# Edge counts of a graph network, built from narrow one-hot rows for 25 destinations at a time

## The chip, the cores and the metric

One NeuronCore of a Trainium2 chip runs the whole program. Its engines work side by side: TensorE (PE in the profile, with its weight loads as PEld), VectorE (DVE), ScalarE (ACT), GpSimd (POOL) and SyncE (SP), which only issues DMAs. They wait for each other by semaphores. TensorE writes its products to PSUM, eight banks of 512 fp32 columns, called `B[0]` to `B[7]` here. The metric is the time of one execution on the device, in microseconds.

## What is computed

Two layers of a graph network with attention and feed-forward parts on 1,250 nodes of 512 features. The part at issue is the mean over neighbours, which both layers use. From the reference's inputs:

```python
src = jnp.concatenate([_s, _d, _loop])     # 41,250 edges
dst = jnp.concatenate([_d, _s, _loop])
_o = jnp.argsort(dst, stable=True)
src = src[_o]
dst = dst[_o]                              # sorted by destination
```

A layer adds the features of all sources of a destination's edges (`jax.ops.segment_sum(x[src], dst, n)`) and divides by the number of edges of that destination, at least 1. The kernel writes this as a product: it counts for every pair of nodes how many edges run from source s to destination d, keeps the counts as a 1,250 x 1,250 matrix `AT` in fp16, and multiplies the features by it.

## The kernel before, in words

All engines run programs written out by hand, in the order in which they stand in the file; no planner moves anything. `Own` and `Banks` are bookkeeping for semaphores: `own.step` makes VectorE wait for its own instruction before the next, `bk.filled` waits until TensorE has filled a bank, `bk.acquire` until a bank has been emptied. Nodes go in ten tiles of 125 (`NT`, `TP`). fp32 values are kept as a high and a low fp16 part, and a product of two such values takes three passes (`PASSES`).

The stages in question, in order of time:

- Layer norm, keys (`mix_k`), and then the edge lists: six transposes on TensorE (L1003) turn them into `SRC` and `DST` with 128 edges (a chunk) in each column, and VectorE prepares them (L1377 to L1386). 323 chunks hold the 41,250 edges.
- Queries (L1012 to L1032, L1389 to L1420): VectorE shifts, sums and scales each softmax, ScalarE takes exponentials, TensorE transposes. GpSimd adds a bias to the keys at L548 meanwhile. Values (L1034, L1444), context (L1038), and the product that is added to `X` (L1477).
- A plan: for each of the ten tiles of destinations the first chunk and the number of segments of 18 chunks (`SEG`), found with a reduction over partitions on GpSimd (L553), read by each engine into registers (`plan`, L335). Here it is two segments a tile, 20 in all.
- The counts (L1068, L1490, L756, L562): for each chunk a one-hot row of the destination within its tile, 128 wide, six at once (`ONEHOT_D`, L1501), and one of the source, 626 wide (`ONEHOT_S`). Two sources share a column, the second with the value 4096. VectorE makes three of four source rows (L1504), ScalarE the fourth in two instructions (L767, L770). TensorE multiplies them, 2 x 314 columns a chunk (L1078). After each segment ScalarE turns the sums into integers (L750), VectorE takes them apart (L1487, L1488), and GpSimd adds them up (L571). After each tile TensorE transposes the ten blocks (L1060), ScalarE writes the high part and VectorE the low part of `AT` (L743, L379).
- The degrees: a column of ones in the source row counts each destination's edges; VectorE spreads their reciprocals over a diagonal (L1518) and TensorE over all partitions (L1090), once for each layer, the second time in the middle of the transposes of `ln2_T` (L1164 to L1166). SP stores the low part of the counts, 3,052 KB, to memory (L418).
- The mean, `neighbours` (L1105): 240 products of about 416 columns. VectorE multiplies by the reciprocal degrees (L1539). Its first run is `agg0`, its second `agg1`. Rounds of three banks; bank 0 is used again after six groups of 20 products.
- GpSimd adds BETA to `X` in ten instructions (L558) as soon as the attention has been added to `X`.

## Time and profile before

| | us |
|---|---|
| three timed runs | 1447.76, 1444.25, 1447.54 |
| their median | 1447.54 |
| span of the profiled execution, first instruction to last | 1444.7 |
| median less span | 2.84 |
| TensorE busy (matmul) | 1071.2 (74%) |
| VectorE busy | 784.6 (54%) |
| ScalarE busy | 471.2 (33%) |
| GpSimd busy | 417.0 (29%) |

The profile gives no other time of the profiled execution than its span, so what lies around it can only be read as the 2.84 us by which the median of the timed runs is longer. A busy share is an average over stages: VectorE is the engine that is hardly ever idle during the counts, and is mostly idle in the feed-forward part.

### The profile page before, as it was taken

What the parts mean: (1) busy time and instruction counts of PE and PEld (TensorE: products, weight loads), DVE (VectorE), ACT (ScalarE), POOL (GpSimd) and SP (SyncE); (2) the same over time, 40 slices, a digit from 0 to 9 for tenths busy, and PEclk for the clock granted to TensorE, in tenths of its full rate; (3) what the DMA queues carried; (4) which work ended last, traced back from release to release, by engine and by line L of the source; (5) the groups of instructions that cost most, each with busy time, mean ns of one, the idle gap of its engine ahead of it and who ended that gap; (6) DMA issues with size and microseconds to landing.
All of it is one profiled execution on the core that took longest, in us unless ns stands there. A gap on an engine that the chain in (4) does not pass through costs nothing.

```text
span 1444.7 us, 18526 instructions
## 1 busy us (share of the span) xinstructions
PE 1071.2 (74%) x5660; PEld 657.1 (45%) x5660; DVE 784.6 (54%) x1284; ACT 471.2 (33%) x717; POOL 417.0 (29%) x249
## 2 busy tenths in 40 slices
PE   1978766666658886599999979999879712887830
PEld 1545633333334453245555645555576511555520
DVE  4395489999983366255541254130545551566633
ACT  1434056666651202154430032123212101444510
POOL 2462044343440000244420064130000243243433
PEclk9998968888778998799999989999989755899975
DMA  4300000000002000821110001010000026677545
GB/s 133 107 30 22 23 0 1 1 0 1 1 1 87 22 0 0 305 66 44 47 56 5 0 1 59 30 59 0 29 1 1 30 74 165 176 216 227 178 113 154
DMA packets 62154, 89.01 MB, mean 62 GB/s; under 512 B 9905, under 2 KB 30005, under 8 KB 61967
## 3 DMA queue, kind: packets, MB, share of 16 engines
q1 hardware_dynamic: 53132, 77.92, 17.3%
q0 software_dynamic: 8960, 10.29, 2.7%
q8 instruction: 36, 0.59, 0.2%
q14 instruction: 26, 0.21, 0.1%
HBM read 56.90 MB, written 31.25 MB: 61 GB/s over the span
## 4 chain that ended last, share of the span: by engine, by line
PE 53%; DVE 16%; issue 13%; ACT 7%; DMA 5%; POOL 3%; DVEq 1%; ACTq 0%; SPq 0%; POOLq 0%
PE PS L954 33%; PE PS L1105 6%; PE PS L1078 5%; DVE ONEHOT_S L1504 3%; DMA GATHER<-slots_out,GIDX 2%; PE PS L1235 2%; PE PS L1128 2%; POOL slots_in L641 2%; DMA STG<-in_L_mix_WkT_dram 2%; DVE XET L1802 1%; ACT AWAY L767 1%; ACT W L900 1%; ACT ONEHOT_S L770 1%; DVE QW L1402 1%; ACT XET L913 1%
## 5 line engine op out<-in xcount | busy, mean ns | idle before, releaser
L1078 PE MATMUL PS<-ONEHOT_S,ONEHOT_D 128*128 128x314 f16 x720 | 150.9, 369 | 87.1 <-DVE ONEHOT_S L1504 70.4
L954 PE MATMUL PS<-XT,GU 128*128 128x416 f16 (+1 forms) x792 | 145.6, 343 | 13.9 <-POOL WD L592 13.9
L1078 PEld LDWEIGHTS PS<-ONEHOT_S,ONEHOT_D 128*128 128x128 f16 x720 | 75.6, 116 | 161.1 <-issue 65.8
L954 PE MATMUL PS<-W,XT 128*125 128x512 f16 x600 | 138.9, 392 | 7.7 <-DVE XN L1568 4.7
L1504 DVE TENSOR_SCALAR ONEHOT_S<-IOTA_S,SRC,SRCV 128x626 f16<-128x626 f16 x280 | 140.4, 561 | 0.2 <-PE PS L1078 0.2
L954 PEld LDWEIGHTS PS<-XT,GU 128*128 128x128 f16 x792 | 77.7, 98 | 86.8 <-issue 28.4
L954 PEld LDWEIGHTS PS<-W,XT 128*125 (+1 forms) x600 | 84.7, 142 | 60.7 <-issue 16.7
L571 POOL TENSOR_TENSOR ACCI<-ACCI,LH 125x1256 int32<-125x1256 int32 x20 | 64.6, 3228 | 135.1 <-DVE LH L1488 135.1
L630 POOL TENSOR_TENSOR W<-STG,W 128x2048 f16<-128x2048 f32 x16 | 65.3, 4083 | 113.9 <-ACT W L900 113.9
L586 POOL TENSOR_TENSOR QUANT<-TERN,QUANT 128x1536 f32<-128x1536 f16 x11 | 34.4, 3125 | 209.3 <-DVE TERN L1557 209.3
L1105 PE MATMUL PS<-AT,XK 125*128 125x416 f16 (+1 forms) x480 | 87.2, 344 | 4.2 <-issue 4.2
L533 POOL TENSOR_TENSOR W<-STG,W 128x2048 f16<-128x2048 f32 x11 | 44.8, 4074 | 144.9 <-ACT W L666 144.9
L954 PE MATMUL PS<-XET,W 128*128 128x312 f16 x384 | 64.1, 333 | 28.9 <-DVE XET L1802 28.9
L767 ACT ACTIVATE AWAY<-IOTA_S,SRCB,SRCV 128x626 f32<-128x626 f16 x80 | 72.7, 909 | 36.7 <-PE PS L1078 32.9
L1807 DVE TENSOR_TENSOR HH<-HTMP,HH 128x624 f16<-128x624 f32 x16 | 43.2, 2702 | 66.3 <-ACT HH L923 66.3
L954 PE MATMUL PS<-XT,W 128*128 128x416 f16 (+1 forms) x432 | 78.1, 339 | 0.0
L954 PE MATMUL PS<-WD,HT 128*125 128x512 f16 x330 | 73.1, 385 | 2.6 <-DVE HT L1604 2.6
L1105 PEld LDWEIGHTS PS<-AT,XK 125*128 x480 | 47.1, 98 | 43.8 <-issue 6.7
L770 ACT ACTIVATE ONEHOT_S<-AWAY,VALUES 128x626 f16<-128x626 f32 x80 | 65.3, 817 | 2.6
L1501 DVE TENSOR_TENSOR ONEHOT_D<-IOTA_D,DREL 128x768 f16<-128x768 f16 x60 | 61.3, 1022 | 8.0 <-DVE DREL L1492 4.4
L954 PEld LDWEIGHTS PS<-XET,W 128*128 128x128 f16 x384 | 40.8, 109 | 53.8 <-issue 35.0
L954 PE MATMUL PS<-W,HH 128*104 128x512 f16 x288 | 64.6, 379 | 0.0
(270 smaller groups left out, 1753.6 us busy)
## 6 DMA issues: line engine op xcount, KB each, us to landing
STG<-in_L_ffn_w_dram SPq DMA_DIRECT2D x32, 512.0 KB, 4.6
slots_in<-ZERO SPq DMA_DIRECT2D x1, 9984.0 KB, 29.8
XE<-slots_in SPq DMA_DIRECT2D x16, 624.0 KB
slots_out<-EO SPq DMA_DIRECT2D x16, 624.0 KB
STG<-in_L_mix_w_qkv_dram SPq DMA_DIRECT2D x3, 1024.0 KB, 5.2
counts_low_kept<-AT SPq DMA_DIRECT2D x1, 3051.8 KB
STG<-in_L_ffn_w_gateT_dram SPq DMA_DIRECT2D x11, 256.0 KB, 3.0
STG<-in_L_ffn_w_upT_dram SPq DMA_DIRECT2D x11, 256.0 KB, 3.4
```

Of the source, the lines that this page charges most:

```text
L533: g.tensor_tensor(w[:, 1, :], STG[stage_slot(n)][:, :], w[:, 0, :], ALU.subtract)\
L571: g.tensor_tensor(acc[:, :, :], acc[:, :, :], LH[:, :, :], ALU.add).then_inc(acc_added, 1)
L586: g.tensor_tensor(QUANT[:, par, :, :], TERN[:, :, :], QUANT[:, par, :, :], ALU.mult)\
L630: g.tensor_tensor(W[e % 3][:, 1, :], STG[(e + NU + 1) % 2][:, :], W[e % 3][:, 0, :], ALU.subtract)\
L767: s.activation(AWAY[:, :], IOTA_S[:, :], ACT.Abs, bias=SRCB[:, ds(first + j, 1)], scale=SRCV[:, ds(first + j, 1)])\
L770: s.activation(ONEHOT_S[:, j % RING, 0:ONE_COL], AWAY[:, :], ACT.Relu, bias=VALUES[:, j:j + 1], scale=-1.0)\
L954: last = te.matmul(dst, a, b, start=(n == 0), stop=(n == len(pairs) - 1))
L1078: last = te.matmul(PS[:, ds((before + i) % 2 * 2 + (4 + h), 1), 0:HW].rearrange("p a c -> p (a c)"), ONEHOT_D[:, j // BATCH, j % BATCH, :] ...
L1105: ins = te.matmul(B[3 * u + c][:, 0:n], XK[:, pa, sb, ds(i * 256 + 128 * u, 128)], AT[:, pb, sb, lo:lo + n], start=first and sb == 0, stop ...
L1501: v.tensor_tensor(ONEHOT_D[:, j // BATCH, :, :], IOTA_D[:, :].unsqueeze(1).to_broadcast([128, BATCH, 128]), DREL[:, T % 2, ds(first + j, B ...
L1504: v.tensor_scalar(ONEHOT_S[:, j % RING, 0:ONE_COL], IOTA_S[:, :], SRC[:, ds(first + j, 1)], SRCV[:, ds(first + j, 1)], ALU.is_equal, ALU.m ...
L1807: v.tensor_tensor(HH[:, par, 1, :, :].rearrange("p m c -> p (m c)"), HTMP[:, par, :], HH[:, par, 0, :, :].rearrange("p m c -> p (m c)"), A ...
```

## The change

The destinations are taken in 50 windows of 25. A window is given 8 chunks of 128 edges, counted from the first chunk that isn't wholly below it; these are fixed numbers, so no engine reads a plan into registers. For each chunk VectorE makes two rows: one of the source within its tile of 125, 128 wide (`OHS`), and one of tile of source and destination together, 250 wide and padded to 252 (`OHC`). TensorE multiplies them, 250 columns a chunk, and adds up a window's 8 chunks in one bank, where they stand as `AT` wants them: no transposes, no integers, no second high or low part. ScalarE alone copies each bank to `AT`. GpSimd has no part in it, and ScalarE makes no one-hot rows.

The chunks are chosen by products: flags of chunks wholly below a window are added up over partitions (`plan_first`), compared with chunk numbers (`SEL`), and the selected chunks are fetched by multiplying the edge lists by `SEL` (`plan_scalars`). These steps stand between the queries. A flag `FARI` says whether some window needs more than 8 chunks; if so, every engine goes through a second version that takes all 41 x 8 chunks for each window. The degrees are now sums over `AT`, 30 products with a matrix of ones (`deg0`), which stand on all partitions at once; VectorE takes their reciprocal, 1,250 wide. SP stores one row of them and reads it back, spread over the partitions, for the second layer. The low part of the counts is stored only where the flag is set.

The core of the diff:

```diff
-SEG = 18
...
+WIN, NW = 25, N // 25
+SEG = 8
+NSEG = ER // SEG + 1
+WC = WIN * NT
+WCP = WC + 2
+ROUND = 12582912.0
...
-        ONEHOT_S = at("ONEHOT_S", [128, RING, 2 * HW], F16, "XN")
...
+        OHS = at("OHS", [128, 2, SEG, 128], F16, "XN", 5024)
+        OHC = at("OHC", [128, 2, SEG, WCP], F16, "XN", 9120)
...
+            bk.after_products(sp, "down")
+            sp.wait_ge(degrees_stored, 16)
+            sp.dma_start(DG[:, :], degrees_kept.partition_broadcast(128)).then_inc(degrees_back, 16)
...
-            pool.wait_ge(lohi_local, 1)
-            g.partition_all_reduce(LOHIR[:, :, :].rearrange("p a t -> p (a t)"), LOHI[:, :, :].rearrange("p a t -> p (a t)"), 128,
...
-                    pool.wait_ge(lohi_ready, before + i + 4)
-                    pool.wait_ge(acc_added, before + i + 2)
-                    g.tensor_tensor(acc[:, :, :], acc[:, :, :], LH[:, :, :], ALU.add).then_inc(acc_added, 1)
...
+            for T in range(NW):
+                bk.filled(act, "counts", T % 2, T // 2)
+                s.activation(AT[:, 0, :, T * WIN:(T + 1) * WIN], B[T % 2][:TP, 0:WC].rearrange("p (s d) -> p s d", s=NT), ACT.Copy)\
+                    .then_inc(bank_free[T % 2], 1)
...
+            pe.wait_ge(chunks_below, 1)
+            bk.acquire(pe, "plan_first", 6, 0)
+            sum_products(B[6][:, 0:NW], [(ONES16[:, :], IND[:, gg, :]) for gg in range(3)]).then_inc(bank_full[6], 1)
...
+                if i == 1:
+                    pe.wait_ge(chunks_chosen, 1)
+                    for a in range(2):
+                        bk.acquire(pe, "plan_scalars", 6 + a, 0)
+                        sum_products(B[6 + a][:, 0:NW * SEG], [(IDX16[:, a, gg, :], SEL[:, gg, :]) for gg in range(3)])\
+                            .then_inc(bank_full[6 + a], 1)
...
+            pe.wait_ge(outside_ready, 1)
+            bk.acquire(pe, "plan_flag", 6, 0)
+            te.matmul(B[6][:, 0:1], ONES[:, :], RED[:, 2, 0:1], start=True, stop=True).then_inc(bank_full[6], 1)
...
+            for T in range(NW):
+                pe.wait_ge(onehot_ready, T + 1)
+                bk.acquire(pe, "counts", T % 2, T // 2)
+                sum_products(B[T % 2][:TP, 0:WC], [(OHS[:, T % 2, j, 0:TP], OHC[:, T % 2, j, 0:WC]) for j in range(SEG)])\
+                    .then_inc(bank_full[T % 2], 1)
+            far = far_flag(pe)
+            bk.after_evacuation(pe, "counts")
+            with pe.If(far == 1):
...
+            for c, (lo, n) in enumerate(CHUNKS):
+                b = DEG_BANKS[c]
+                bk.acquire(pe, "deg0", b, 0)
+                for sb in range(NT - 1):
+                    te.matmul(B[b][:, 0:n], ONES16[:TP, :], AT[:, 0, sb, lo:lo + n], start=(sb == 0), stop=False, skip_group_check=True)
+                with pe.If(far == 1):
+                    for sb in range(NT):
+                        te.matmul(B[b][:, 0:n], ONES16[:TP, :], AT[:, 1, sb, lo:lo + n], start=False, stop=False, skip_group_check=True)
+                te.matmul(B[b][:, 0:n], ONES16[:TP, :], AT[:, 0, NT - 1, lo:lo + n], start=False, stop=True, skip_group_check=True)\
+                    .then_inc(bank_full[b], 1)
...
-            normed_T("ln2_T", 2 * NT, XN2, range(NT // 2))
-            degrees("deg1", 1)
-            normed_T("ln2_T", 2 * NT, XN2, range(NT // 2, NT))
+            normed_T("ln2_T", 2 * NT, XN2)
...
+            dve.wait_ge(edges_float, 1)
+            own.mark(v.tensor_reduce(RED[:, 0, :], IDX16[:, 1, :, :], AX.X, ALU.max))
+            own.step(v.tensor_scalar(TMP[:, :, :], IDX16[:, 1, :, :], 0.0, 2.0 * N, ALU.is_lt, ALU.mult))
+            own.step(v.tensor_tensor(TMP[:, :, :], TMP[:, :, :], IDX16[:, 1, :, :], ALU.add))
+            own.mark(v.tensor_reduce(RED[:, 1, :], TMP[:, :, :], AX.X, ALU.min))
+            own.step(v.tensor_scalar(RED[:, 2, :], RED[:, 0, :], 0.0, 4.0 * N, ALU.is_lt, ALU.mult))
+            own.step(v.tensor_tensor(RED[:, 0, :], RED[:, 0, :], RED[:, 2, :], ALU.add))
+            v.tensor_tensor(IND[:, :, :], by_window(THR[:, :]), by_group(RED[:, 0, :]), ALU.is_gt).then_inc(chunks_below, 1)
...
+                for gg in range(3):
+                    last = v.tensor_scalar(SEL[:, gg, :], LOJ[:, :, :].rearrange("p t j -> p (t j)"), CHUNK[:, gg:gg + 1], None, ALU.is_equal)
...
+                step.step(v.tensor_scalar(SBLK[:, :], B[6][:, 0:NW * SEG], -(TP - 1) / 2, 1 / TP, ALU.add, ALU.mult))
+                step.step(v.tensor_scalar(SBLK[:, :], SBLK[:, :], ROUND, None, ALU.add))
+                step.step(v.tensor_scalar(SBLK[:, :], SBLK[:, :], -ROUND, None, ALU.add))
+                step.mark(v.scalar_tensor_tensor(SLO[:, :], SBLK[:, :], -float(TP), B[6][:, 0:NW * SEG], ALU.mult, ALU.add))
+                step.step(v.scalar_tensor_tensor(COMB[:, :], B[7][:, 0:NW * SEG], float(NT), SBLK[:, :], ALU.mult, ALU.add))
...
+            bk.filled(dve, "plan_first", 6, 0)
+            own.step(v.tensor_tensor(LOJ[:, :, :], B[6][:, 0:NW].unsqueeze(2).to_broadcast([128, NW, SEG]),
+                                     STEP[:, :].unsqueeze(1).to_broadcast([128, NW, SEG]), ALU.add))
+            choose(own, chunks_chosen)
+            own.mark(v.scalar_tensor_tensor(OVL[:, :, :], by_window(THR[:, :]), WIN - 0.5, by_group(RED[:, 1, :]), ALU.add, ALU.is_gt))
+            own.step(v.tensor_scalar(OUTSIDE[:, 1, :, :], IND[:, :, :], -1.0, 1.0, ALU.mult, ALU.add))
+            own.mark(v.tensor_tensor(OVL[:, :, :], OVL[:, :, :], OUTSIDE[:, 1, :, :], ALU.mult))
+            v.tensor_tensor(OUTSIDE[:, 0, :, :], by_group(CHUNK[:, :]), by_window(B[6][:, 0:NW]), ALU.subtract).then_inc(bank_free[6], 1)
+            bk.after_evacuation(dve, "plan_first")
+            own.step(v.tensor_scalar(OUTSIDE[:, 1, :, :], OUTSIDE[:, 0, :, :], SEG - 0.5, None, ALU.is_gt))
+            own.step(v.tensor_scalar(OUTSIDE[:, 0, :, :], OUTSIDE[:, 0, :, :], -0.5, None, ALU.is_lt))
+            own.step(v.tensor_tensor(OUTSIDE[:, 0, :, :], OUTSIDE[:, 0, :, :], OUTSIDE[:, 1, :, :], ALU.add))
+            own.step(v.tensor_tensor(OUTSIDE[:, 0, :, :], OUTSIDE[:, 0, :, :], OVL[:, :, :], ALU.mult))
+            v.tensor_reduce(RED[:, 2, 0:1], OUTSIDE[:, 0, :, :].rearrange("p g t -> p (g t)"), AX.X, ALU.add).then_inc(outside_ready, 1)
...
-                        v.tensor_scalar(ONEHOT_S[:, j % RING, 0:ONE_COL], IOTA_S[:, :], SRC[:, ds(first + j, 1)],
-                                        SRCV[:, ds(first + j, 1)], ALU.is_equal, ALU.mult).then_inc(onehot_ready, 1)
...
+            for T in range(NW):
                 if T >= 2:
...
+                    bk.filled(dve, "counts", T % 2, T // 2 - 1)
+                for j in range(SEG):
+                    c = T * SEG + j
+                    v.tensor_scalar(OHS[:, T % 2, j, :], IOTA_S[:, :], SLO[:, c:c + 1], None, ALU.is_equal)
+                    last = v.tensor_scalar(OHC[:, T % 2, j, :], IOTA_C[:, :], float(WC * T), COMB[:, c:c + 1], ALU.add, ALU.is_equal)
+                last.then_inc(onehot_ready, 1)
+
+            far = far_flag(dve)
+            with dve.If(far == 1):
...
+            for b, (lo, n) in zip(DEG_BANKS, CHUNKS):
+                bk.filled(dve, "deg0", b, 0)
+                v.tensor_scalar(DG[:, lo:lo + n], B[b][:, 0:n], 1.0, None, ALU.max).then_inc(bank_free[b], 1)
+            bk.after_evacuation(dve, "deg0")
+            v.reciprocal(DG[:, :], DG[:, :]).then_inc(degrees_ready, 1)
...
-            degrees("deg1", 1)
+            transposed_low("ln2_T", 2)
+            dve.wait_ge(degrees_back, 16)
```

What stands in a row on each engine, at three places. VectorE, from the keys' bias (`KDIAG`) to the second round of query shifts, before (`SRC`, `DST` are the edge lists, `QW` the queries):

```order
L1373 TENSOR_TENSOR KDIAG<-IDN,COL 128x512
L1377 COPY DST<-PS 128x384
L1379 COPY SRC<-PS 128x384
L1380 TENSOR_SCALAR SRCV<-PS 128x384
L1382 TENSOR_SCALAR SRCV<-SRCV 128x384
L1384 TENSOR_SCALAR TMP<-SRC 128x384
L1385 TENSOR_TENSOR SRC<-SRC,TMP 128x384
L1386 SCALAR_TENSOR_TENSOR SRCB<-SRC,SRCV 128x384
L1396 SCALAR_TENSOR_TENSOR QW<-PS,BC 125x512 x2
L1399 TENSOR_REDUCE SM_140<-QW 125x8 x2
L1402 TENSOR_TENSOR QW<-QW,SM_140 125x512 x2
L1396 SCALAR_TENSOR_TENSOR QW<-PS,BC 125x512 x2
```

The same stretch of VectorE now, from the first round of query shifts on:

```order
L1348 TENSOR_TENSOR QW<-QW,SM_133 125x512 x2
L1353 TENSOR_TENSOR LOJ<-PS,STEP 128x400
L1322 TENSOR_SCALAR SEL<-LOJ,CHUNK 128x400 x3
L1356 SCALAR_TENSOR_TENSOR OVL<-THR,RED 128x150
L1357 TENSOR_SCALAR OUTSIDE<-IND 128x150
L1358 TENSOR_TENSOR OVL<-OVL,OUTSIDE 128x150
L1359 TENSOR_TENSOR OUTSIDE<-CHUNK,PS 128x150
L1361 TENSOR_SCALAR OUTSIDE<-OUTSIDE 128x150
L1362 TENSOR_SCALAR OUTSIDE<-OUTSIDE 128x150
L1363 TENSOR_TENSOR OUTSIDE<-OUTSIDE 128x150
L1364 TENSOR_TENSOR OUTSIDE<-OUTSIDE,OVL 128x150
L1365 TENSOR_REDUCE RED<-OUTSIDE 128x1
```

Seven instructions on the edge lists before the first round have become seven others of about that size, and thirteen new ones stand between the first and the second round.

TensorE, from the last transposes of the counts to the first layer's mean, before (`DIAG` holds the reciprocal degrees):

```order
L1078 MATMUL PS<-ONEHOT_S,ONEHOT_D 128x314 x2
L1070 REGISTER_ALU
L1070 COMPARE_AND_BRANCH
L1060 MATMUL PS<-IDN,ACC_80 125x125 x10
L1090 MATMUL PS<-DIAG,ONES 128x418
L1090 MATMUL PS<-DIAG,ONES 128x416 x2
L1060 MATMUL PS<-IDN,ACC_81 125x125 x10
L1097 TENSOR_LOAD FARI
```

The same place of TensorE now, from behind the second version of the counts on, which the flag guards (the 400 products of L883 stand ahead of it); L1024 runs only with the flag set:

```order
L996 UNCONDITIONAL_BRANCH
L1021 MATMUL PS<-AT,ONES_125 128x418 x9
L1022 COMPARE_AND_BRANCH
L1024 MATMUL PS<-AT,ONES_125 128x418 x10
L1022 UNCONDITIONAL_BRANCH
L1025 MATMUL PS<-AT,ONES_125 128x418
L1021 MATMUL PS<-AT,ONES_125 128x416 x9
```

Three products and the last twenty transposes have become thirty products, of which the first bank's ten are shown.

TensorE in the second layer, around the transposes of the normed features (`XN_97`), before:

```order
L971 REGISTER_ALU
L971 COMPARE_AND_BRANCH
L964 MATMUL PS<-IDN,XN_97 128x125 x20
L1090 MATMUL PS<-DIAG,ONES 128x418
L1090 MATMUL PS<-DIAG,ONES 128x416 x2
L964 MATMUL PS<-IDN,XN_97 128x125 x20
L1097 TENSOR_LOAD FARI
```

There the 40 transposes now stand in one piece, without the three products between them and without the load of the flag behind them.

## Rows read from the trace of the kernel before

**Rows 1.** The page's fourth part: the chain that ended last, by engine.
```profile
PE 53%; DVE 16%; issue 13%; ACT 7%; DMA 5%; POOL 3%; DVEq 1%; ACTq 0%; SPq 0%; POOLq 0%
```

**Rows 2.** Busy time by stretch (queries; values and context; counts; mean).
```profile
core 0: us, PE busy (x) PEld busy (x) DVE busy (x) ACT busy (x) POOL busy (x), PEclk, DMA share, GB/s
75.40:125.20 49.80, 36.10 (x162) 23.82 (x163) 46.71 (x71) 14.99 (x22) 23.04 (x13) 0.85 0.06 22
125.20:174.90 49.70, 46.30 (x282) 34.84 (x280) 20.45 (x54) 9.50 (x14) 10.43 (x4) 0.98 0.11 32
174.90:443.40 268.50, 168.58 (x827) 89.97 (x827) 246.70 (x434) 165.90 (x231) 109.11 (x71) 0.79 0.00 1
443.40:449.00 5.60, 5.60 (x19) 2.63 (x20) 0.00 (x0) 0.00 (x0) 0.00 (x0) 0.58 0.30 121
449.00:489.00 40.00, 39.16 (x223) 21.24 (x220) 11.83 (x22) 6.14 (x12) 0.00 (x0) 1.00 0.14 59
```

**Rows 3.** Groups by form, 178 to 443 us; `xcount | busy, mean ns | idle before`.
```profile
L1078 PE MATMUL PS<-ONEHOT_S,ONEHOT_D 128*128 128x314 f16 x720 | 150.9, 369 | 87.1 <-DVE ONEHOT_S L1504 70.4 <-ACT ONEHOT_S L770 15.7
...
L743 ACT ACTIVATE AT<-PS 125x250 f16<-125x250 f32 x10 | 3.8, 377 | 0.0
```

**Rows 4.** Waits, 178 to 443 us: total, times, longest.
```profile
POOL ACCI L571 <- DVE LH L1488: 135.1, 20, 9.5
PE PS L1078 <- DVE ONEHOT_S L1504: 70.4, 33, 5.5
```

**Rows 5.** One line, L1504: ns min/median/max, first and last start.
```profile
L1504 DVE TENSOR_SCALAR ONEHOT_S<-IOTA_S,SRC,SRCV x280: 427/440/2967, 178.9 to 422.6; 128x626 f16<-128x626 f16 x140
```

**Rows 6.** Timeline, start of the counts: start us, us for all, engine, line.
```profile
177.17 0.36 DVE L1492 TENSOR_SCALAR DREL<-DST 128x384 f16<-128x384 f32 x1 [2.21 <-issue]
...
178.85 1.85 DVE L1504 TENSOR_SCALAR ONEHOT_S<-IOTA_S,SRC,SRCV 128x626 f16<-128x626 f16 x5
...
184.44 12.38 POOL L558 TENSOR_TENSOR X<-X,BC 125x512 f32 x9 [0.31 <-issue]
184.87 5.30 DVE L1504 TENSOR_SCALAR ONEHOT_S<-IOTA_S,SRC,SRCV 128x626 f16<-128x626 f16 x4
```

**Rows 7.** Timeline, VectorE's instructions with none, one and two operands by partition.
```profile
109.48 1.29 DVE L1402 TENSOR_TENSOR QW<-QW,SM 125x512 f32<-125x512 f32 x2
...
124.42 0.35 DVE L1423 TENSOR_SCALAR TMP<-IDXF 128x384 f32<-128x384 f32 x1
124.80 0.56 DVE L1424 TENSOR_TENSOR TMP<-TMP,IDXF 128x384 f32<-128x384 f32 x1
...
558.75 3.40 DVE L1584 SCALAR_TENSOR_TENSOR X<-XN,RSTD,X 125x512 f32<-125x512 f32 x5
...
971.60 3.45 DVE L1639 TENSOR_SCALAR G<-G,GCOL 128x1250 f32<-128x1250 f32 x4
...
1093.72 2.35 DVE L1692 TENSOR_SCALAR STG<-STG 128x2048 f32<-128x2048 f32 x2
```

**Rows 8.** Timeline, the queries and the first value bank.
```profile
77.56 14.30 POOL L548 TENSOR_TENSOR EK<-EK,KTOP 125x512 f32 x10 [15.65 <-ACT KTOP L709]
...
81.87 0.69 DVE L1396 SCALAR_TENSOR_TENSOR QW<-PS,BC 125x512 f32<-125x512 f32 x1 [0.37 <-PE PS L954]
...
86.50 1.28 DVE L1396 SCALAR_TENSOR_TENSOR QW<-PS,BC 125x512 f32<-125x512 f32 x2
...
89.00 3.41 DVE L1402 TENSOR_TENSOR QW<-QW,SM 125x512 f32<-125x512 f32 x2
...
129.15 0.69 DVE L1444 SCALAR_TENSOR_TENSOR V<-PS,BC 125x512 f32 x1 [1.99 <-PE PS L954]
```

**Rows 9.** Timeline, the first layer's mean.
```profile
443.40 44.77 PE L1105 MATMUL PS<-AT,XK 125*128 125x418 f16 x240 [4.17 <-issue]
```

**Rows 10.** Timeline, the second layer from its norm to its mean.
```profile
844.44 13.24 POOL L540 TENSOR_TENSOR XK<-XN,XK  x10 [77.53 <-ACT XK L676]
...
856.59 2.85 PE L964 MATMUL PS<-IDN,XN 125*128 125x125 f32 x20
...
859.35 42.46 PE L1105 MATMUL PS<-AT,XK 125*128 125x418 f16 x240
```

371 lines of the change are left out of this document (113 added, 258 removed).

## The prediction, made before the changed kernel had run

> **What bounds the kernel now.** I read the page's chain first, then busy time by stretch, then groups, waits and timeline of the counts. The chain gives PE 53% and DVE 16% [rows 1]: TensorE sets the end in most of the program, but not everywhere. Busy time by stretch shows where it doesn't [rows 2]: from 174.90 to 443.40 us, 268.5 us, VectorE is busy 246.7 us and TensorE 168.6, and from 75.40 to 125.20 us VectorE is busy 46.7 of 49.8. In the mean behind the counts TensorE is never idle. So a VectorE instruction taken out of or put into these two stretches counts almost in full; elsewhere it mostly counts for nothing.
>
> Within the counts TensorE waits for VectorE's source rows 70.4 us in 33 long waits [rows 4], and for ScalarE's 15.7 us [rows 3]. GpSimd's 135.1 us of waiting [rows 4] is idleness of an engine with little to do, no bound. The reader should also see what GpSimd does to VectorE: five source rows take 1.85 us where GpSimd is still, and four take 5.30 us while it adds to X [rows 6]; the longest single record of that line is 2,967 ns against a median of 440 [rows 5]. One VectorE instruction gets through for each of GpSimd's.
>
> **The price of one narrow row.** No row of before shows a 128- or 252-wide fp16 comparison with one operand by partition. What VectorE's time is made of can be read off. Records of neighbours overlap by about 0.08 us, so what counts is the spacing. Five 626-wide rows, whose own record is 0.44, take 1.85: spacing (1.85 - 0.44)/4 = 0.353 [rows 5, 6]. Without an operand by partition two of 2,048 fp32 take 2.35 [rows 7], spacing 1.135; one of 384 has a record of 0.35 against 1.135 + 0.08 for 2,048, so an element costs 0.865/1,664 = 0.00052 us, and the fixed part of the spacing is 1.135 - 1.065 = 0.07. With two operands by partition, four of 1,250 take 3.45, spacing 0.842, fixed part 0.842 - 0.650 = 0.192 [rows 7]. Then 0.353 - 0.192 = 0.161 for 626 fp16 elements, 0.000257 each, half of fp32. One operand by partition: (3.40 - 0.08)/5 = 0.664 against (1.29 - 0.08)/2 = 0.605 for two-tensor instructions of the same 512 elements [rows 7], so +0.06, and the fixed part is 0.07 + 0.06 = 0.13.
>
> So `OHS` costs 0.13 + 128 x 0.000257 = 0.163 and `OHC` 0.13 + 252 x 0.000257 = 0.195; a pair 0.358, and 400 pairs 143.2 us. Bounds: with the fixed part 0.07 a pair is 0.238 (95 us), with 0.192 it is 0.482 (193 us). I take the middle one, because the one-operand row shows just that step.
>
> The Trainium skill, "VectorE: DVE Perf Modes", section on the TRN2 errata, speaks against the change: it says that a fixed cost is paid for each instruction and advises tiles of at least 512 elements, and it measured about 150 cycles at 0.96 GHz for the fixed part. By that a pair would be (150 + 32)/0.96 + (150 + 63)/0.96 = 0.41 us, an estimate from that page, and the forecast would come out at 1,371 us. The trace agrees that the fixed part outweighs the elements (0.13 of 0.163), but back to back it shows 0.07 to 0.192, not 0.156 for all.
>
> **The counts, before 268.5 us.** What goes: 2.2 us of reading the plan ahead of the first row [rows 6] and again at every tile, all source rows, GpSimd's 20 long additions with the VectorE time they block, ScalarE's rows, the transposes, and the tail of integers, diagonal and low part. What stands there now:
> - 400 pairs: 143.2 us.
> - GpSimd's ten additions of BETA stay and fall into the first windows. Nine take 12.38 us [rows 6], ten 13.8; VectorE gets ten rows through in that time instead of 13.8/0.179 = 77: 12.0 us lost. Bounds 0 (they don't block these rows) and 13.8.
> - Per window TensorE has 8 products of 250 columns. At full clock 223 products of 416 columns take 39.16 us [rows 2], 0.176 each, so 250 columns are 0.106, at the half clock 0.21: 1.7 us a window against VectorE's 2.86. It's hidden behind the rows of the next window, except for the last: 1.7 + 0.3 for its first product. ScalarE's copy of 125x250 is 0.38 [rows 3], hidden too, except the last.
> - Flag and branch around the second version: the load of such a number and its registers is a part of the 4.17 us in which TensorE stood idle before the mean [rows 9], during which other engines still finished the flag; I take 1.0, bounds 0 and 4.
> - 30 products for the degrees: 30 x 0.176 = 5.3 us. The granted clock was 0.58 in the mean's first 5.6 us and 1.00 after [rows 2]; that ramp, 240 x 0.176 = 42.2 against 44.77 [rows 9], is 2.6 us, and is paid once, before as now.
> - The reciprocal of 1,250 elements isn't shown by any row. The mean needs it only for its evacuations, and bank 0 is used again after six groups of 20 products, 6 x 20 x 0.176 = 21 us. It costs nothing up to some 15 us (12 ns an element), and I cost it at 0; were it 25 us, it would cost 10.
>
> Sum 143.2 + 12.0 + 2.0 + 0.4 + 1.0 + 5.3 = 163.9, against 268.5: -104.6 us.
>
> **The queries.** Seven instructions ahead of the first shift replace seven: 0, because the second query bank is waited for until 81.87 us anyway [rows 8]. Between first and second round 13 are new, at 86.50. GpSimd's additions last from 77.56 to 91.86, ten of them, 1.43 each [rows 8]. The first new one (400 wide, from PSUM) takes 0.57; each of the three `SEL` gets through with one addition of GpSimd, to 91.9. The nine that follow, 150 wide: two-tensor instructions have a record of 0.56 at 384 [rows 7], 0.31 at 150, each followed by a wait for its own end, 0.33: 3.0. So the second round starts at 94.9, 8.4 late. It gets back what it lost to GpSimd itself, 3.41 against 1.29 [rows 7, 8]: -2.1. GpSimd's next work may catch one more: +0.7. Together +7. Bounds: nothing blocked, 0.57 + 3 x 0.24 + 3.0 - 2.1 = 2; all 13 blocked, 13 x 1.43 - 6 = 12.6. The five on `SBLK` behind the queries replace eight on the edges, and VectorE waits 1.99 us for the first value bank [rows 8]: 0. The plan behind the values (and the new flag) lies beside TensorE's context products: 0.
>
> **The second layer.** The diagonal and three products leave the middle of the transposes, whose second half starts at 856.59 [rows 10]. The mean then has to wait for GpSimd's low parts, 844.44 + 13.24 = 857.68, and starts at 857.7 instead of 859.35: -1.6, bounds -1.7 and 0. The degrees read back for it are 640 KB that land beside the norm. Storing the counts goes too; no engine stood waiting for it.
>
> **Sum**: +7.0 - 104.6 - 1.6 = -99.2. Span 1444.7 - 99.2 = 1345.5; the timed median is 2.84 above the span of before: 1348.3.
>
> **Rivals.**
> - A, the fixed part is larger. The two-operand row [rows 7] speaks for it, and that narrow instructions without a wait in between occur nowhere in before. Pair 0.482: +49.6, 1,398. Chance 0.15. The Trainium skill's rule above is a milder form of it, with 1,371 us.
> - B, GpSimd blocks nothing in the counts, and little in the queries: -12.0 - 5: 1,331. For it: the rows hold VectorE for only 0.03 to 0.07 us of moving elements. Against: single records stretched with every addition [rows 6]. Chance 0.12.
> - C, the handshake per window sets the pace: if TensorE and the semaphores needed 3.4 us a window with two buffers, 170 + 5 instead of 155: +20, 1,368. Against: 1.7 us at the half clock. Chance 0.05.
> - D, slower than before. The comparison against a partition's number at these widths isn't packed, and VectorE moves one element at a time, as L1402 and L1424 do (records of 1.29 - 0.605 = 0.69 at 512 and 0.56 at 384 [rows 7], 0.00104 us each): 0.13 + 0.133 and 0.13 + 0.262, pair 0.655, 262 us for 400, +119: 1,467, 1.4% slower. It decides from a pair of 0.358 + 99.2/400 = 0.606 us on. Against: 626 elements in 0.353. Chance 0.03.
> - E, the flag is set. The edges of a window span 7 or 8 chunks in the reference's inputs (counted from them), and 8 are allowed, so there is no reserve. If it were set, 50 x 328 pairs would cost 5,900 us. Chance 0.01.
> - My forecast 0.64.
>
> **The numbers.** 1,348 us. 8 times in 10: B is taken in, C too, and the lower part of A: 1,327 to 1,392. A measurement of this kernel tells 0.3% from no change. Faster by more: all but D, E and a little for what I have not seen, 0.95; within: 0.01; slower: 0.04.
>
> **What would show it.** The mean's first product at about 443.4 + 7 - 104.6 = 346 us. `OHS` and `OHC` spaced 0.163 and 0.195 us apart, a window each 2.86 us, but one row for each GpSimd addition in the first 14 us. TensorE waiting in each window for VectorE, and VectorE never for TensorE. Second query round near 95 us. Wrong if VectorE's records are spaced 0.25 us or more, or if it idles between windows.

## The result and the profile after

| | us |
|---|---|
| four timed runs after | 1346.34, 1344.48, 1342.24, 1339.02 |
| their median | 1343.36 |
| four runs before beside them, median | 1447.65 (1444.25 to 1449.62) |
| ratio | 0.9283, 95% interval 0.9261 to 0.9305 |
| profiled execution after: time, span | 1346.34, 1344.6 |

The change makes the kernel 7.2% faster. The forecast of 1,348 is 4.6 us above the median. By spans it is closer: 1444.7 - 1344.6 = 100.1 us gone, and the sum said 99.2.

The chain that ended last in the changed kernel, first by engine, then the first part of its list by line:

```profile
PE 51%; DVE 24%; issue 11%; DMA 6%; ACT 5%; POOL 3%; DVEq 0%; SPq 0%; ACTq 0%; POOLq 0%
PE PS L883 36%; PE PS L1038 6%; DVE OHC L1420 6%; DVE OHS L1419 5%; DMA GATHER<-slots_out,GIDX 3%; PE PS L1163 2%; PE PS L1058 2%; DMA STG<-in_L_mix_WkT_dram 2%; POOL slots_in L597 2%; DVE XET L1721 2%; ACT W L829 1%; PE PS L893 1%; DVE QW L1348 1%; DVE HH L1726 1%; ACT XET L842 1%
```

VectorE's share has gone up from 16% [rows 1] to 24%, though the program is shorter: the two one-hot lines are 11% of 1344.6, 148 us, and no other engine stands in the chain there. Busy time by stretch, of the counts, their tail and the mean:

```profile
core 0: us, PE busy (x) PEld busy (x) DVE busy (x) ACT busy (x) POOL busy (x), PEclk, DMA share, GB/s
181.00:335.10 154.10, 94.39 (x392) 75.25 (x392) 154.05 (x801) 18.95 (x49) 12.76 (x11) 0.51 0.00 1
335.10:345.00 9.90, 9.05 (x38) 5.05 (x39) 1.19 (x2) 0.38 (x1) 0.00 (x0) 0.66 0.01 2
345.00:390.00 45.00, 42.52 (x242) 23.08 (x239) 21.59 (x26) 7.71 (x13) 0.00 (x0) 1.00 0.00 1
```

Against the third line of [rows 2]: 268.5 us have become 154.1 + 9.9. VectorE is busy in all of the 154.1, TensorE's granted clock has fallen from 0.79 to 0.51 (the 1.2 GHz level), and the mean no longer begins with a slow piece of 0.58; that piece now lies in the tail. The groups of the counts (TensorE, then VectorE):

```profile
L883 PE MATMUL PS<-OHC,OHS 128*125 128x250 f16 x400 | 96.3, 422 | 60.5 <-DVE OHC L1420 60.5
...
L1420 DVE TENSOR_SCALAR OHC<-IOTA_C,COMB 128x252 f16<-128x252 f16 x400 | 141.3, 380 | 0.0
L1419 DVE TENSOR_SCALAR OHS<-IOTA_S,SLO 128x128 f16<-128x128 f16 x400 | 133.6, 347 | 0.0
```

All of TensorE's idle time is put down to VectorE, and VectorE has none. In [rows 3] TensorE waited for two engines. The two busy sums, 274.9 us in a stretch of 154, show that neighbouring records overlap, so the means 380 and 347 are no price. The timeline of the start and the end of the counts gives it:

```profile
181.01 0.25 DVE L1419 TENSOR_SCALAR OHS<-IOTA_S,SLO 128x128 f16<-128x128 f16 x1
181.17 0.28 DVE L1420 TENSOR_SCALAR OHC<-IOTA_C,COMB 128x252 f16<-128x252 f16 x1
181.36 0.25 DVE L1419 TENSOR_SCALAR OHS<-IOTA_S,SLO 128x128 f16<-128x128 f16 x1
181.41 12.30 POOL L534 TENSOR_TENSOR X<-X,BC 125x512 f32 x10 [30.36 <-DVE X L1412]
181.53 1.29 DVE L1420 TENSOR_SCALAR OHC<-IOTA_C,COMB 128x252 f16<-128x252 f16 x1
182.74 1.27 DVE L1419 TENSOR_SCALAR OHS<-IOTA_S,SLO 128x128 f16<-128x128 f16 x1
...
194.70 1.93 PE L883 MATMUL PS<-OHC,OHS 128*125 128x250 f16 x8 [14.45 <-DVE OHC L1420]
...
334.58 0.47 DVE L1420 TENSOR_SCALAR OHC<-IOTA_C,COMB 128x252 f16<-128x252 f16 x1
...
335.10 1.93 PE L883 MATMUL PS<-OHC,OHS 128*125 128x250 f16 x8 [0.94 <-DVE OHC L1420]
337.07 0.38 ACT L697 ACTIVATE AT<-PS 125x250 f16<-125x250 f32 x1 [2.48 <-PE PS L883]
...
337.88 3.31 PE L1021 MATMUL PS<-AT,ONES 125*128 125x418 f16 x9 [0.85 <-ACT AT L697]
...
345.07 2.11 PE L1038 MATMUL PS<-AT,XK 125*128 125x418 f16 x11
...
345.99 7.97 DVE L1449 RECIPROCAL DG<-DG 128x1250 f32<-128x1250 f32 x1
```

Starts are 0.16 and 0.19 apart as long as GpSimd is still, and one row starts every 1.2 us while it adds. In the last windows of this one execution the records have grown to 0.44 and 0.47, but they still start 0.36 a pair apart. The queries, VectorE and GpSimd:

```profile
83.13 0.69 DVE L1342 SCALAR_TENSOR_TENSOR QW<-PS,BC 125x512 f32<-125x512 f32 x1 [1.90 <-PE PS L883]
...
88.46 0.56 DVE L1353 TENSOR_TENSOR LOJ<-PS,STEP 128x400 f16<-128x400 f32 x1
...
89.06 3.87 DVE L1322 TENSOR_SCALAR SEL<-LOJ,CHUNK 128x400 f16<-128x400 f16 x3
90.90 1.91 POOL L506 TENSOR_SCALAR STG<-STG 128x2048 f32<-128x2048 f32 x1
92.84 0.30 DVE L1356 SCALAR_TENSOR_TENSOR OVL<-THR,RED 128x150 f32<-128x150 f32 x1
...
95.37 1.28 DVE L1342 SCALAR_TENSOR_TENSOR QW<-PS,BC 125x512 f32<-125x512 f32 x2
96.57 1.27 DVE L1345 TENSOR_REDUCE SM<-QW 125x8 f32<-125x512 f32 x2
...
97.87 1.29 DVE L1348 TENSOR_TENSOR QW<-QW,SM 125x512 f32<-125x512 f32 x2
```

The second round starts at 95.37 instead of 86.50 [rows 8], and its subtraction (two tensors, twice) takes 1.29 instead of 3.41. The first round was late too: its second bank comes at 83.13 instead of 81.87, and the first new instruction starts at 88.46.

### The profile page after: what moved, and what is told of

Read it like the earlier page. It is cut to its first block, busy times and chain, and to the rows that moved or that the text cites. A ratio compares the mean times of both kernels' runs of the same rounds, so it can differ in the third digit from the quotient of the medians.

```text
span 1344.6 us, 15808 instructions
## 1 busy us (share of the span) xinstructions
PE 1004.3 (75%) x5263; PEld 647.2 (48%) x5263; DVE 694.2 (52%) x1642; ACT 325.4 (24%) x536; POOL 318.4 (24%) x188
## 4 chain that ended last, share of the span: by engine, by line
PE 51%; DVE 24%; issue 11%; DMA 6%; ACT 5%; POOL 3%; DVEq 0%; SPq 0%; ACTq 0%; POOLq 0%
PE PS L883 36%; PE PS L1038 6%; DVE OHC L1420 6%; DVE OHS L1419 5%; DMA GATHER<-slots_out,GIDX 3%; PE PS L1163 2%; PE PS L1058 2%; DMA STG<-in_L_mix_WkT_dram 2%; POOL slots_in L597 2%; DVE XET L1721 2%; ACT W L829 1%; PE PS L893 1%; DVE QW L1348 1%; DVE HH L1726 1%; ACT XET L842 1%
## 5 line engine op out<-in xcount | busy, mean ns | idle before, releaser
L883 PE MATMUL PS<-XT,GU 128*128 128x416 f16 (+1 forms) x792 | 145.4, 343 | 13.9 <-POOL WD L548 13.9
L883 PE MATMUL PS<-W,XT 128*125 128x512 f16 x600 | 139.5, 394 | 7.8 <-DVE XN L1486 4.7
L883 PE MATMUL PS<-OHC,OHS 128*125 128x250 f16 x400 | 96.3, 422 | 60.5 <-DVE OHC L1420 60.5
L1420 DVE TENSOR_SCALAR OHC<-IOTA_C,COMB 128x252 f16<-128x252 f16 x400 | 141.3, 380 | 0.0
L1419 DVE TENSOR_SCALAR OHS<-IOTA_S,SLO 128x128 f16<-128x128 f16 x400 | 133.6, 347 | 0.0
L883 PEld LDWEIGHTS PS<-XT,GU 128*128 128x128 f16 x792 | 77.6, 98 | 86.5 <-issue 28.0
L542 POOL TENSOR_TENSOR QUANT<-TERN,QUANT 128x1536 f32<-128x1536 f16 x11 | 34.4, 3123 | 349.0 <-DVE TERN L1474 349.0
L883 PEld LDWEIGHTS PS<-OHC,OHS 128*125 128x125 f16 x400 | 76.8, 223 | 79.8 <-DVE OHC L1420 79.8
L883 PEld LDWEIGHTS PS<-W,XT 128*125 (+1 forms) x600 | 85.0, 143 | 61.4 <-issue 17.7
L883 PE MATMUL PS<-XET,W 128*128 128x312 f16 x384 | 62.8, 328 | 27.2 <-DVE XET L1721 27.2
L883 PE MATMUL PS<-XT,W 128*128 128x416 f16 (+1 forms) x432 | 78.1, 339 | 0.0
L883 PE MATMUL PS<-WD,HT 128*125 128x512 f16 x330 | 73.1, 386 | 2.6 <-DVE HT L1522 2.6
L893 PE MATMUL PS<-IDN,XN 125*128 125x125 f32 x160 | 28.2, 351 | 50.7 <-DVE XT L1274 30.4
L883 PEld LDWEIGHTS PS<-XET,W 128*128 128x128 f16 x384 | 40.3, 107 | 51.3 <-issue 33.4
L883 PE MATMUL PS<-W,HH 128*104 128x512 f16 x288 | 64.6, 379 | 0.0
L697 ACT ACTIVATE AT<-PS 125x250 f16<-125x250 f32 x50 | 19.3, 387 | 171.2 <-PE PS L883 171.2
L883 PEld LDWEIGHTS PS<-WD,HT 128*125 x330 | 45.8, 139 | 29.9 <-issue 4.4
```

What stands on the lines that cost most here:

```text
L542: g.tensor_tensor(QUANT[:, par, :, :], TERN[:, :, :], QUANT[:, par, :, :], ALU.mult)\
L883: last = te.matmul(dst, a, b, start=(n == 0), stop=(n == len(pairs) - 1))
L893: last = te.transpose(B[b][:, k * TP:(k + 1) * TP], XN[:, i, k * 128:(k + 1) * 128], IDN[:TP, :TP])
L1419: v.tensor_scalar(OHS[:, T % 2, j, :], IOTA_S[:, :], SLO[:, c:c + 1], None, ALU.is_equal)
L1420: last = v.tensor_scalar(OHC[:, T % 2, j, :], IOTA_C[:, :], float(WC * T), COMB[:, c:c + 1], ALU.add, ALU.is_equal)
```

## The experiments

Each starts from the changed kernel; 5, 8 and 11 build on earlier ones. Two measures are given: the median with the ratio to the kernel before, which for the changed kernel is 0.9283, so that 0.001 is 1.45 us; and distances in the trace, which leave out what happens elsewhere. Half-widths of the ratios are 0.002 to 0.004, some 3 to 6 us.

**1. GpSimd's additions behind the counts.**

```diff
             bk.after_evacuation(pool, "mix_out")
+            pool.wait_ge(onehot_ready, NW)
             with pool.Fori(0, NT) as i:
                 g.tensor_tensor(X[:, ds(i, 1), :], X[:, ds(i, 1), :], BETA.unsqueeze(1), ALU.add)...
```

> GpSimd's ten BETA additions wait for the last window's one-hots instead of running beside the first ones; nothing else is changed. Theory (the additions and the one-hots share something and go one for one, 12.30 us in the changed kernel's trace): the counts shorten by ten one-hots' worth of waiting, 10 x (1.2 - 0.18) = 10 to 12 us, the first window's products start about 3.2 us after its first one-hot instead of 13.7, and the additions then run beside the degree sums and the reciprocal, which have room: time 1343.4 - 11 = 1,332 us (1,330 to 1,335). Rival (the slow rows at the start have another cause, such as the first use of the code or of the buffers): the slow rows stay where they are and the time is 1,343 us. Second rival (the additions cost as much in their new place, by delaying the reciprocal and the first means on VectorE): the counts are 11 us shorter, the first mean waits, 1,338 to 1,343.

Measured 1335.27 us, ratio 0.9228 (0.9193 to 0.9263). Timeline of its counts:

```profile
181.71 0.24 DVE L1420 TENSOR_SCALAR OHS<-IOTA_S,SLO 128x128 f16<-128x128 f16 x1
...
184.70 1.10 PE L884 MATMUL PS<-OHC,OHS 128*125 128x250 f16 x8 [3.76 <-DVE OHC L1421]
...
325.17 1.93 PE L884 MATMUL PS<-OHC,OHS 128*125 128x250 f16 x8 [0.94 <-DVE OHC L1421]
...
325.46 12.28 POOL L535 TENSOR_TENSOR X<-X,BC 125x512 f32 x10 [173.87 <-DVE OHC L1421]
...
336.34 7.97 DVE L1450 RECIPROCAL DG<-DG 128x1250 f32<-128x1250 f32 x1
```

The first window's products start 3.0 us after its first row instead of 13.7, and the 400 pairs end after 143.4 us instead of 154.0. The additions block the rows; they cost 10.6 us there. In the new place they cost nothing that shows. Most of them run while VectorE waits for the degree products, the last one beside the reciprocal, which takes 7.97 as before. The first product of the mean comes 153.7 us after the first row instead of 164.1.

**2. The flag operations behind V's memset.**

```diff
-            own.mark(v.scalar_tensor_tensor(OVL[:, :, :], ...
-            (7 more; the one that reads B[6] stays)
             for i in range(NT // 2):
                 ...
             own.step(v.memset(V[:, :, :, 128:130], 1.0))
+            own.mark(v.scalar_tensor_tensor(OVL[:, :, :], ...
+            (7 more)
```

> Eight of the nine VectorE operations that work out the far flag (92.84 to 95.37 us in the changed kernel's trace; the one that reads PSUM stays) move behind the memset of V's extra columns, where VectorE waits for TensorE for 1.9 us between two evacuations. Theory (VectorE is busy without a gap from the first query round to the edge numbers, and TensorE's V stretch starts when it ends): everything behind starts 2.53 - 0.34 = 2.2 us earlier, 1,341.2 us (1,340.3 to 1,342). Rival (a wait further on, for TensorE's products or GpSimd's shares, takes the gain up): 1,343.4 us, with a longer wait in front of the one-hots.

Measured 1339.44 us, ratio 0.9261 (0.9230 to 0.9292). From the first query operation to the first row 98.5 us (80.71 to 179.23) instead of 100.5 (80.54 to 181.01): 1.95 us. The theory holds; the time agrees but would not show it alone.

**3. An odd width.** `WCP = WC + 1` for `WC + 2`.

> The window's one-hot is 251 columns wide instead of 252, so that its rows begin at odd multiples of 2 bytes and have an odd number of elements; counts are the same. Theory of the prediction (a fixed spacing and 0.000257 us per 2-byte element, whatever the layout): 400 x 0.000257 less, 0.1 us, 1,343.3 us. Rival (the 0.000257 is the rate of elements taken in groups, and an odd row loses it; 4-byte comparisons go at about twice to four times that per element, which is what case D of the prediction priced): 252 x 0.000257 x 1 to 3 = 0.065 to 0.19 us more per row, 400 rows, 26 to 78 us: 1,369 to 1,421 us; TensorE's 1.93 us a window stay hidden.

Measured 1342.35 us, ratio 0.9304 (0.9262 to 0.9345); a pair still starts every 0.358 us. Neither the odd number nor the odd start of a row costs anything here.

**4. Four source rows of each window on ScalarE.**

```diff
+            def act_onehots(T):
+                ...
+                for j in range(4):
+                    c = T * SEG + j
+                    last = s.activation(AB[:, T % 2, j, :], IOTA_S[:, :], ACT.Abs, bias=SLO[:, c:c + 1], scale=-1.0)
+                last.then_inc(act_away, 1)
+                act.wait_ge(act_away, T + 1)
+                s.activation(OHS[:, T % 2, 0:4, :], AB[:, T % 2, :, :], ACT.Relu, bias=ONES[:, 0:1], scale=-1.0).then_inc(act_rows, 1)
...
-                    v.tensor_scalar(OHS[:, T % 2, j, :], IOTA_S[:, :], SLO[:, c:c + 1], None, ALU.is_equal)
+                    if j >= 4:
+                        v.tensor_scalar(OHS[:, T % 2, j, :], IOTA_S[:, :], SLO[:, c:c + 1], None, ALU.is_equal)
```

> ScalarE, busy 19 of 154 us in the counts, makes four of each window's eight source one-hots (four Abs of 128 columns, one Relu of 512), VectorE the other four and all eight window one-hots. Theory (VectorE alone sets the window, and TensorE and ScalarE have room down to 1.93 us and about 2.2 us): a window falls from 2.87 to 8 x 0.195 + 4 x 0.163 = 2.21 us, 50 x 0.65 = 32 us: 1,311 us (1,308 to 1,318). Rival 1 (ScalarE needs more than a window's time for five operations, the evacuation and two waits, above 2.87 us): no gain or a loss, 1,343 us or more. Rival 2 (TensorE's products, at 0.24 us each at the 1.2 GHz level, with the handshake set the window at about 2.4 to 2.6 us): 1,320 to 1,330 us.

Measured 1309.62 us, ratio 0.9074 (0.9034 to 0.9115). Busy time of 80 us in the middle of its counts:

```profile
205.00:285.00 80.00, 49.65 (x291) 39.68 (x291) 80.00 (x435) 78.49 (x219) 0.00 (x0) 0.83 0.00 1
```

A window takes 2.22 us instead of 2.87. ScalarE is busy 78.5 of 80 us, so this share is about the largest that helps. The granted clock is 0.83, where the changed kernel has 0.50, and the 30 degree products, which now find the 2.4 GHz level, take 5.3 us instead of 7.2 up to the mean. First row to the mean's first product: 129.5 us for 164.1, 34.6 less, of which 50 x 0.65 + 1.9 make 34.4.

**5. The chunk choice behind the second query round's subtraction,** on top of experiment 2: `bk.filled(dve, "plan_first", 6, 0)`, `LOJ`, `choose(own, chunks_chosen)` and the one `OUTSIDE` that reads the bank move below `q_shift(1)`.

> On top of the kernel with the late flag operations: the chunk choice (LOJ, three SEL, and the operation that reads its bank) moves behind the second query round's subtraction. In the changed kernel the three SEL take 3.87 us beside GpSimd's last additions of KTOP (0.74, 1.33 and 1.95 us for equal work); 400 columns by the count's spacing would be 0.23 us each. Theory (the second and third SEL wait for GpSimd, and the second round's work has reads that GpSimd disturbs less): first query operation to first one-hot falls from 98.7 us in the late-flags kernel by 1 to 3 us, time 1,337 to 1,338.5 beside its 1,339.4. Rival (VectorE pays the same to GpSimd, now on the second round's two-input subtractions, 1.75 us instead of 0.61 each beside additions): 98.7 us, no change, 1,339.4. Second rival (TensorE waits for SEL before its sums for the edge numbers, now 3 to 5 us later, and the transposes queued behind them come late): 1 to 4 us slower.

Measured 1338.92 us, ratio 0.9277 (0.9250 to 0.9304). Its VectorE in the queries:

```profile
88.50 1.27 DVE L1342 SCALAR_TENSOR_TENSOR QW<-PS,BC 125x512 f32<-125x512 f32 x2
89.70 1.26 DVE L1345 TENSOR_REDUCE SM<-QW 125x8 f32<-125x512 f32 x2
91.00 2.96 DVE L1348 TENSOR_TENSOR QW<-QW,SM 125x512 f32<-125x512 f32 x2
93.88 0.56 DVE L1357 TENSOR_TENSOR LOJ<-PS,STEP 128x400 f16<-128x400 f32 x1
94.47 0.79 DVE L1322 TENSOR_SCALAR SEL<-LOJ,CHUNK 128x400 f16<-128x400 f16 x3
```

`SEL` three times takes 0.79 us alone and 3.87 beside GpSimd: 3.1 us were blocking. Not all of it was additions: the third `SEL` took 1.95 us beside GpSimd's next instruction, the `TENSOR_SCALAR` on `STG` above (1.91 us), which has one input tensor. Here that instruction holds up the subtraction instead (2.96 instead of 1.29), so 1.7 of the 3.1 come back at once, and the distance to the first row falls only by 0.8 us. The rival is nearly right.

**6. The source row without an operand by partition.** `SLO[:, c:c + 1]` becomes `5.0`.

> The source one-hot compares with the constant 5 in place of each partition's own number; the counts are then of node 5 of each block alone and every later value differs, the work stays the same. Theory of the prediction (0.13 us of a row's spacing is fixed, 0.06 of it comes with the one operand by partition): the source row falls from 0.163 to 0.10 us, 400 x 0.06 = 24 us: 1,319 us. Rival (the 0.13 us is the same with or without such an operand, the whole of it is the operation's own): 1,343 us. TensorE's 1.93 us a window and ScalarE's 0.38 stay below the 2.4 us that VectorE then needs.

Measured 1314.30 us, ratio 0.9101 (0.9071 to 0.9130). VectorE's groups in 80 us of its counts:

```profile
L1420 DVE TENSOR_SCALAR OHC<-IOTA_C,COMB 128x252 f16<-128x252 f16 x270 | 74.2, 275 | 0.0
...
L1419 DVE TENSOR_SCALAR OHS<-IOTA_S 128x128 f16<-128x128 f16 x270 | 49.0, 182 | 0.0
```

Here 270 pairs start in 80 us, where the changed kernel has 224: 0.297 us a pair, 0.061 less, as read from [rows 7]. That is 24.4 us of the 29 by which the median falls, and 1.9 more are the degree products at the higher clock. From the first row to the mean's first product the trace has 26.8 us less (137.3 for 164.1); the other 2.3 of the median lie outside this stretch and within the uncertainty.

**7. Three reciprocals in place of one.**

> The reciprocal of the 1,250 degrees is taken three times one after the other (the third gives the first's value), 16.0 us more on VectorE ahead of the first means. Theory of the prediction (one reciprocal is hidden, the cover reaches some 15 us): TensorE fills six banks with 120 products in 21.1 us, from 345.1 to 366.2, and needs the first bank back then; the first mean leaves at 354.2 + 16 + 0.6 = 370.8 us; so 4.6 us of 16 show: 1,348 us (1,347 to 1,349). Rival A (nothing of the reciprocal is hidden, TensorE ends waiting for the means anyway): 1,359 us. Rival B (the stage has still more room, since the means catch up): 1,343 us.

Measured 1343.47 us, ratio 0.9315 (0.9281 to 0.9349). Timeline of its mean:

```profile
343.66 21.30 PE L1038 MATMUL PS<-AT,XK 125*128 125x418 f16 x120
...
360.58 7.97 DVE L1451 RECIPROCAL DG<-DG 128x1250 f32<-128x1250 f32 x1
...
368.76 1.59 DVE L1459 TENSOR_TENSOR MTMP<-PS,DG 128x418 f32<-128x418 f32 x3 [0.21 <-DVE DG L1451]
...
369.49 23.60 PE L1038 MATMUL PS<-AT,XK 125*128 125x418 f16 x120 [4.53 <-DVE MTMP L1459]
```

TensorE does its 120 products and then waits 4.53 us, where 4.6 were expected. So one reciprocal has 11.4 us of cover left. But the wait isn't the whole price. The last 120 products take 23.60 us where the first took 21.30, at a mean granted clock of 0.90 instead of 1.00, and the mean lasts 49.43 us instead of 42.45: 7.0 more, not 4.6. The total alone can't tell: the median is where it was, the ratio is 0.0032 (4.6 us) higher.

**8. Experiments 1, 2 and 4 together.**

> GpSimd's BETA additions behind the counts, the flag operations behind V's memset, and four source rows a window by ScalarE, all at once. Theory (the three gains have different places and add up): by the traces -10 us, -2 us and -34 us from 1,343.4: 1,297 us (1,294 to 1,302). Rival (with ScalarE's rows, ScalarE at 2.18 us a window is nearly as late as VectorE at 2.22, and the additions' slow rows at the start were partly hidden behind it, so that their gain is below 10 us): 1,300 to 1,306.

Measured 1295.30 us, ratio 0.8966 (0.8941 to 0.8991): 48 us below the changed kernel and 10.3% below the one before. The mean's first product is at 297.94 us instead of 345.07, 47.1 earlier. The 400 window rows take 110.9 us, 121.6 in experiment 4: the additions' 10.6 us were not hidden behind ScalarE.

**9. Every product twice.** `for j in range(SEG)` becomes `for j in range(SEG) for _ in range(2)`.

> Each window's eight products are done twice into the same sum (counts are then twice what they should be, every count alike); VectorE's work is unchanged. In the changed kernel TensorE is at 1.2 GHz through the counts (granted clock 0.50) and eight products take 1.93 us of each 2.87, hidden. Theory (the level is what TensorE gets in this stage whatever it does): 16 products take 16 x 0.208 + 0.3 = 3.6 us a window and set it, 50 x 0.75 = 38 us: 1,381 us. Rival (the granted clock goes up once TensorE has little idle time in the window, as in the kernel with ScalarE's rows, where eight products took 0.9 us at a mean clock of 0.81): 16 products take about 1.9 us at 2.4 GHz and stay hidden, 1,343 us, and the degree sums behind them are 1.9 us shorter at the full clock: 1,341 us.

Measured 1340.54 us, ratio 0.9280 (0.9257 to 0.9303). The same 80 us:

```profile
205.00:285.00 80.00, 53.73 (x448) 47.09 (x447) 80.00 (x448) 10.85 (x28) 0.00 (x0) 1.00 0.00 1
```

and in the kernel of experiment 1, with eight products as in the changed one:

```profile
205.00:285.00 80.00, 53.72 (x224) 42.81 (x223) 80.00 (x448) 10.84 (x28) 0.00 (x0) 0.50 0.00 1
```

TensorE's busy time is the same, with twice the products at twice the granted clock. VectorE keeps its 448 rows. My first theory was wrong: TensorE could do twice the work in this stage and hide it.

**10. Ramps in 4-byte floats.** `IOTA_C` and `IOTA_S` become `F32`; the one-hots stay F16.

> Both ramps that the one-hots are compared with are held in 4-byte floats instead of 2-byte ones; the one-hots themselves stay 2-byte, the result is the same. This prices case D of the prediction (comparisons that do not run at the 2-byte rate). Theory (a row then goes by the 4-byte slope: 400 columns in 0.403 us of spacing at the edge numbers, less 0.07 fixed, 0.00083 us per element): source row 0.13 + 0.106 = 0.24, window row 0.13 + 0.21 = 0.34, pair 0.58 instead of 0.358 us, 400 x 0.22 = 88 us: 1,431 us. Rival (only the output's type sets the rate, since one operand is a number per partition): 1,343 us. Beside GpSimd's ten additions: if what blocks VectorE is its packed reading, the first ten rows are no longer 1.2 us each, and some 10 us of the 88 do not show (1,421); if any row from SBUF is blocked they stay so.

Measured 1382.45 us, ratio 0.9577 (0.9551 to 0.9602). Timeline of its start:

```profile
180.32 12.43 POOL L534 TENSOR_TENSOR X<-X,BC 125x512 f32 x10 [29.86 <-DVE X L1412]
...
180.37 1.29 DVE L1419 TENSOR_SCALAR OHS<-IOTA_S,SLO 128x128 f16<-128x128 f32 x1
181.58 1.36 DVE L1420 TENSOR_SCALAR OHC<-IOTA_C,COMB 128x252 f16<-128x252 f32 x1
...
193.27 0.27 DVE L1419 TENSOR_SCALAR OHS<-IOTA_S,SLO 128x128 f16<-128x128 f32 x1
193.46 0.34 DVE L1420 TENSOR_SCALAR OHC<-IOTA_C,COMB 128x252 f16<-128x252 f32 x1
193.72 0.27 DVE L1419 TENSOR_SCALAR OHS<-IOTA_S,SLO 128x128 f16<-128x128 f32 x1
```

Spacings are 0.195 and 0.26, a pair 0.456: 0.098 more for 380 elements, 0.000258 us each on top of the 0.000257 of 2-byte input. An element from a 4-byte ramp thus costs 0.000515 us, twice as much, as the 0.00052 that the prediction read from [rows 7]; with that value a pair comes to 0.458. The 39 us are what the time shows. Both theories miss: I took my slope not from [rows 7] but from the instructions on `SBLK`, each of which waits for its own end, and left that wait in it. That their output is 4-byte too is not the reason: so is that of the instructions of [rows 7]. GpSimd blocks these rows just as it does the 2-byte ones.

**11. Experiments 8 and 5 together.**

> The combined kernel (1,295.3 us) with the chunk choice behind the second query round's subtraction as well. Theory (its own run showed 0.8 us less from the first query operation to the first one-hot, 97.9 against 98.7, since the wait for GpSimd moved from three SEL to one two-input subtraction that took 2.36 us instead of 0.61): 1,294.5 us. Rival (the difference is lost further on): 1,295.3. Neither can be told from the other by the total alone; the trace's distance of the two points can: 97.9 or 98.7 us.

Measured 1296.54 us, ratio 0.8967 (0.8942 to 0.8993), the same as experiment 8. From the first query operation to the first window row 97.4 us, in experiment 8 98.5. The 1.1 us are there but can't be told in the total.

## Why the prediction was right, point by point

- **The price of a row: right.** Predicted 0.163 and 0.195, pair 0.358; the 400 pairs take 143.4 us in experiment 1, 143.2 were predicted. Each part held by itself: the operand by partition 0.06 (experiment 6: 0.061), the slope with the element's size (experiment 10). The Trainium skill, "VectorE: DVE Perf Modes", section on the TRN2 errata, would have a pair at 0.41 us (an estimate from its fixed part, which it gives for the duration of a single operation). The trace doesn't agree for the distances of instructions one behind the other: 0.358, and 0.297 when one operand by partition goes. Its direction, that the fixed part outweighs the elements, is right: 0.13 of 0.163. The time that the prediction gave for 0.41 us is a little off: 400 x 0.053 on top of 1,348 are 1,370 us, not 1,371.
- **GpSimd's additions: right in kind, 1.4 us too dear.** 10.6 for 12.0 us. One row did get through for each. But I had taken the length of ten additions from [rows 6], 13.8, where GpSimd runs beside 626-wide rows; beside the narrow ones ten last 12.30. Rival B (nothing blocked) falls.
- **The tail: 10.0 us for 8.7.** Last products 1.93 and copy 0.38 as expected; then 0.43 beyond the copy until the degree products start, which takes in the flag (1.0 expected for it); then 7.2 us for 30 products instead of 5.3. The ramp of TensorE's clock was not left out of the sum but put into the mean. It is now in the degree products, and the mean runs at 1.00 from its first product: 42.45 us instead of 44.76, so it gives 2.3 back. The ramp was indeed "paid once, before as now", in another place. What the prediction missed is that the ramp can go: in experiments 4, 6 and 9 TensorE comes out of the counts at a higher granted clock and the same 30 products take 5.3 us.
- **The reciprocal: right.** 7.97 us for 1,250 elements, which no row of before showed, hidden. Experiment 7 puts the end of the cover at about 19.4 us behind the reciprocal's start, so the bound of 15 was careful as to where the wait begins. It said nothing of the clock behind such a wait, which in experiment 7 cost another 2.3 us.
- **The queries: +6.1 for +7.** Second round 8.87 us late for 8.4, of which blocking of `SEL` is 3.1 (experiment 5). That the two are so near is in part luck. I had put the first round at 0, but 1.96 of the 8.87 lie ahead of the first new instruction (88.46 for 86.50): the second bank comes 1.26 us later, with TensorE's granted clock at 0.51 from 76.5 to 79 us where it was 1.00 before. The new instructions take 6.91. The further collision with GpSimd for which I had added 0.7 did come, but within the 8.87, at the third `SEL`, and the nine small ones took 2.5 for 3.0. Given back: 2.1 as said, and 0.65 more.
- **Counts in all: -104.4 for -104.6,** from 268.5 to the 164.06 us between 181.01 and 345.07. This is nearer than its parts: the additions were 1.4 us too dear and the tail 1.3 too cheap, and the two cancel.
- **The second layer: -3.1 for -1.6.** The mean starts at 757.92 us, 412.85 behind the first mean's start, for 415.95 before. But 2.3 of the 3.1 are the first mean's own, from the ramp that left it; the rest of the layer gives 0.8 where 1.6 were forecast. GpSimd's ten low parts take 12.04 us instead of 13.24 [rows 10], 1.2 less, which I had left at 13.24, and the wait from their end to the mean has shrunk by 1.2 of the 1.65 expected. Against that, 1.6 are lost between the end of the first mean and the start of the low parts, 1.35 of them on six products behind the mean at a lower clock (5.46 us for 4.11, see the last section). From the second mean's start to the end the changed kernel takes 586.7 us for 585.3: 1.3 lost, which the sum didn't have.
- **From span to time: -1.1.** The profiled execution of after has 1.74 us outside its span, where the median of before stood 2.84 above the span of its profiled execution. So the 2.84 was not what lies around a span: each execution of the kernel before that was timed beside the experiments has 1.7 to 1.9 us there. The forecast's 1,348.3 is 5.0 us above the median: 0.9 by the spans (1345.5 for 1344.6), 1.1 by this, and 3.0 because the profiled execution was the longest of the four.
- **Rivals.** A falls with the spacings. C (handshake per window) falls twice: VectorE never waits, and does not with 16 products either. D falls with them too. Rows from 4-byte ramps, twice as slow an element, give a pair of 0.456, still far from the 0.606 at which the change would have stopped paying; no run had a comparison at D's 0.00104 us an element. E: the flag was not set, since nothing ran in the second version.

The reason given for the change's gain is thus shown: the changed counts are bound by VectorE alone, at a price per row that doesn't depend on TensorE and that GpSimd raises while it adds.
